# Two-layer graph network: the sum of a shared node row read back from memory, and another order of VectorE's work in layer 0

## What was changed

The row shared by two groups is no longer added by a second matmul from the sums of the group before, which stood in `zsum`. SyncE stores group g, waits for the store, and loads one row, at group g+1's first node, into partition 127 of `zrow` (now two buffers); the one-hot `place` sends slot 127 to node row 0 (the `mask` sets its column to 0), so one matmul adds it. The projection fills only slots 0 to 126. The carry one-hot and its operation go. SyncE now stores before it loads the next group. In layer 0, x, y and z are summed in one reduction instead of two adds; VectorE's preparation is split: `place` behind the first pair, the one-hot `sel` and its products behind the fourth pair, after the sum, and then the block's base. In layer 1 the one-hot stays behind the first pair and its products behind the second.

```diff
@@ -92,7 +92,7 @@
     def __init__(self, n, ea, attrs):
         self.n, self.ea, self.attrs = n, ea, attrs
         self.deep = n == 0
-        self.dots = 3 if n == 0 else 2
+        self.dots = 2
         self.ea_counts = 16
         self.func = ACT.Gelu_apprx_tanh if n == 0 else ACT.Silu
...
@@ -293,11 +293,12 @@
         prod = sb("prod", [P, 2, 2, PN])
         sel = sb("sel", [P, 2, TILES, NB, SLOTS])
         rel = sb("rel", [P, TILES])
+        slot_first = sb("slot_first", [P, 1])
         slot_col = sb("slot_col", [P, 1])
         place = sb("place", [P, UNROLL, P])
-        carry = sb("carry", [P, UNROLL, P])
+        mask = sb("mask", [P, 1])
         zA1, zA2, zB = (sb(n, [P, P]) for n in ("zA1", "zA2", "zB"))
-        zrow = sb("zrow", [P, ZW])
+        zrow = sb("zrow", [P, 2, ZW])
         zsum = sb("zsum", [P, UNROLL, ZW])
         earlier = sb("earlier", [P, P])
...
@@ -420,10 +421,14 @@
                 row = sp.value_load(bases[0:1, g.at()], min_val=0, max_val=N_NODES)
                 sp.wait_ge(e["zsum"], g.times(1, 1))
                 sp.sem_inc(e["tick"], 1)
-                if g.has(-1):
-                    sp.wait_ge(e["stored"], g.times(16, 0))
-                    sp.sem_inc(e["tick"], 1)
                 sp.dma_start(acc_dram[L.n][bass.ds(row, P), :], zsum[:, g.b, :]).then_inc(e["stored"], 16)
+
+            def load_carry(g):
+
+                row = sp.value_load(bases[0:1, g.at()], min_val=0, max_val=N_NODES)
+                sp.wait_ge(e["stored"], g.times(16, 0))
+                sp.sem_inc(e["tick"], 1)
+                sp.dma_start(zrow[P - 1:P, g.b % 2, :], acc_dram[L.n][bass.ds(row, 1), :]).then_inc(e["carried"], 16)
             def body(g):
                 b = g.b
...
@@ -431,15 +436,19 @@
                     sp.wait_ge(e["prods"], g.times(PAIRS, -PAIRS * (UNROLL - 1)))
                     sp.sem_inc(e["tick"], 1)
+                if g.j is not None or g.c >= STORE_LAG:
+                    store(g.plus(-STORE_LAG))
                 load_group(sp, L, g.at(), b, e["loaded"][b], e["ea_in"][b])
+                if g.j is None and g.c == 0:
+                    sp.dma_start(zrow[P - 1:P, 0, :], zeros[P - 1:P, 0:ZW]).then_inc(e["carried"], 16)
+                if g.j is not None or g.c >= STORE_LAG:
+                    load_carry(g.plus(1 - STORE_LAG))
                 if L.deep and g.j is None and g.c == UNROLL:
                     load_attr_b(sp)
                     sp.wait_ge(n0["base"], CHUNKS)
                 if L.deep and g.j is None and UNROLL <= g.c < UNROLL + CHUNKS // 2:
                     store_base(sp, 2 * (g.c - UNROLL))
                     store_base(sp, 2 * (g.c - UNROLL) + 1)
-                if g.j is not None or g.c >= STORE_LAG:
-                    store(g.plus(-STORE_LAG))
                 blk = block_at(g, LATE, 3)
                 if blk:
                     load_block(sp, L.n, blk)
...
@@ -453,6 +462,8 @@
                     load_own(sp, blk)
             for c in range(GROUPS - STORE_LAG, GROUPS):
                 store(G(None, c))
+                if c + 1 < GROUPS:
+                    load_carry(G(None, c + 1))
                 if c == GROUPS - UNROLL + READY - UNROLL - 1:
                     sp.wait_ge(e["stored"], 16 * (c + 1))
...
@@ -698,7 +709,10 @@
                 act.wait_ge(e["projected"], g.times(1, 1))
                 if g.has(-1):
                     act.wait_ge(e["combined"], g.times(1, 0))
-                nc.scalar.activation(zrow[:, :], z_ps[:, 0:ZW], ACT.Copy).then_inc(e["z"], 1)
+                used = pairs_of(g) * 2 * SLOTS if last_group(g) else P - 1
+                if used < P - 1:
+                    nc.scalar.activation(zrow[used:P - 1, g.b % 2, :], zeros[used:P - 1, 0:ZW], ACT.Copy)
+                nc.scalar.activation(zrow[0:used, g.b % 2, :], z_ps[0:used, 0:ZW], ACT.Copy).then_inc(e["z"], 1)
             def zsums(g):
...
@@ -941,11 +955,8 @@
             def combine(g):
                 pe.wait_ge(e["z"], g.times(1, 1))
-                rows = slice(0, pairs_of(g) * 2 * SLOTS)
-                last = mm(z_ps[:, 0:ZW], place[rows, g.b, :], zrow[rows, :], True, not g.has(-1))
-                if g.has(-1):
-                    last = mm(z_ps[:, 0:ZW], carry[:, g.b, :], zsum[:, (g.b - 1) % UNROLL, :], False, True)
-                last.then_inc(e["combined"], 1)
+                pe.wait_ge(e["carried"], g.times(16, 16))
+                mm(z_ps[:, 0:ZW], place[:, g.b, :], zrow[:, g.b % 2, :]).then_inc(e["combined"], 1)
             def body(g):
                 for q in range(pairs_of(g)):
...
@@ -1187,15 +1192,16 @@
                     if g.has(-UNROLL):
                         dve.wait_ge(e["combined"], g.times(1, -(UNROLL - 1)))
-                    window, window_before = (
-                        (bases[:, (g.c + k):(g.c + k) + 1] if g.j is None else bases[:, bass.ds(g.j * UNROLL + (g.c + k), 1)])
-                        for k in (0, -1 if g.has(-1) else 0))
+                    window = bases[:, g.c:g.c + 1] if g.j is None else bases[:, bass.ds(g.j * UNROLL + g.c, 1)]
                     step(nc.vector.tensor_tensor(rel[:, :], ints[:, b, TILES:2 * TILES],
                                                  ints[:, b, 2 * TILES:3 * TILES], ALU.subtract))
-                    step(nc.vector.scalar_tensor_tensor(out=slot_col[:, :], in0=ints[:, b, 3 * TILES:NI],
+                    step(nc.vector.scalar_tensor_tensor(out=slot_first[:, :], in0=ints[:, b, 3 * TILES:NI],
                                                         scalar=c_(C_PMOD, 1), in1=window, op0=ALU.add, op1=ALU.subtract))
-                    step(nc.vector.scalar_tensor_tensor(out=carry[:, b, 0:1], in0=window, scalar=c_(C_PART, 1),
-                                                        in1=window_before, op0=ALU.subtract, op1=ALU.is_equal))
+                    own(2)
+                    step(nc.vector.tensor_tensor(slot_col[:, :], slot_first[:, :], mask[:, :], ALU.mult))
+                    own(3)
+                    step(nc.vector.tensor_scalar(place[:, b, :], c_(C_SLOT, P), slot_col[:, 0:1], None, ALU.is_equal))
+                elif part == 1:
                     own(1)
                     if not L.deep:
                         dve.wait_ge(e["y"], g.times(1, 1))
...
@@ -1203,10 +1209,8 @@
                     step(nc.vector.tensor_tensor(
                         sel[:, d, :, NB - 1, :], rel[:, :].unsqueeze(2).to_broadcast([P, TILES, SLOTS]),
                         slots.unsqueeze(1).to_broadcast([P, TILES, SLOTS]), ALU.is_equal))
-                    own(2)
-                    step(nc.vector.tensor_scalar(place[:, b, :], c_(C_SLOT, P), slot_col[:, 0:1], None, ALU.is_equal))
                 else:
-                    own(4)
+                    own(5)
                     step(nc.vector.tensor_tensor(
                         sel[:, d, :, 0:NB - 1, :],
                         sel[:, d, :, NB - 1, :].unsqueeze(2).to_broadcast([P, TILES, NB - 1, SLOTS]),
...
@@ -1220,8 +1224,7 @@
                     vector_times_y(gath[:, g.b], ysb[:, g.b] if L.deep else y_ps).then_inc(e["dots"], 1)
                 else:
                     dve.wait_ge(e["dots"], g.times(L.dots, k))
-                    add = sum_xyz if not L.deep else sum_xy if k == 1 else sum_z
-                    add(dots[:, g.b % 2]).then_inc(e["dots"], 1)
+                    sum_xyz(dots[:, g.b % 2]).then_inc(e["dots"], 1)
             def body(g):
                 after = g.plus(1)
...
@@ -1229,12 +1232,19 @@
                     prods(g, q)
                     if g.has(1):
-                        if q < 2:
-                            prep(after, q)
-                        else:
-                            dot(after, q - 2)
+                        if q == 0:
+                            prep(after, 0)
+                        if q == 0 and not L.deep:
+                            prep(after, 1)
+                        if q == 1 and not L.deep:
+                            prep(after, 2)
+                        if q == 2:
+                            dot(after, 0)
+                        if q == 3:
+                            dot(after, 1)
                         if q == 3 and L.deep:
-                            dot(after, 2)
+                            prep(after, 1)
+                            prep(after, 2)
                     if q == 1:
                         blk = block_at(g, LATE, 1)
                         if blk:
...
@@ -1242,7 +1252,7 @@
                         blk = block_at(g, LATE, 3)
                         if blk:
                             block_invert(dve, L.n, blk)
-                    if q == 2 and L.deep:
+                    if q == 3 and L.deep:
                         for j in range(PAIR):
                             before = block_at(g, LATE + 1, 1 + j)
                             if before:
...
@@ -1369,7 +1377,6 @@
             nc.vector.memset(ones[:, :], 1.0)
             nc.vector.memset(tT2[:, :, :], 0.0)
```

(24 more changed lines are left out.)

## The program it belongs to

```python
def _L0_gnn_ref(...):
    f_s, f_v = _fctp_scalar_attr(xs, xv, Wl1_0, Wl1_1, a)          # node features, [N,64] and [N,32,3]
    sc_s, sc_v = _fctp_scalar_attr(xs, xv, Wsc0, Wsc1, a)
    h = jax.nn.gelu(edge_scalar_attr @ Wfc1 / np.sqrt(8.0))
    h = jax.nn.gelu(h @ Wfc2 / np.sqrt(64.0))
    w = h @ Wfc3 / np.sqrt(64.0)                                   # per edge: w0, w1 (64), w2, w3 (32)
    gs = f_s[edge_src]; gv = f_v[edge_src]                         # gathered rows of the source nodes
    mid0 = w0 * gs * y0[:, None]
    mid1 = w3 * jnp.einsum('euc,ec->eu', gv, y1) * INV_SQRT3
    mid2 = (w1 * gs)[:, :, None] * y1[:, None, :]
    mid3 = w2[:, :, None] * gv * y0[:, None, None]
    seg = lambda x: jax.ops.segment_sum(x, edge_dst, num_segments=N) * inv
    ...
    alpha = mid_s @ Wa * (a / np.sqrt(96.0))[:, None]
    res_s = sc_s + alpha * (mid_s @ Wl2_s ...); res_v = sc_v + alpha * (mid_v @ Wl2_v ...)
# layer 1 is the same in form: one hidden layer with silu, 16 edge attributes, no alpha
x = _layernorm(x + _L0_gnn_ref(x, ..., src, dst))                  # 12500 nodes, 160 features
x = _layernorm(x + _L1_gnn_ref(x, ..., src, dst))                  # 200000 edges, sorted by dst
```

## Where the time went without the edit

| what | value |
|---|---|
| time, median of 3 runs | 4132.89 us (4130.15 to 4133.42) |
| profiled execution: time, span | 4128.08 us, 4126.3 us |
| busy in the span: TensorE, GpSimd, VectorE, ScalarE | 3947.7, 3035.6, 2778.7, 1690.0 us |
| chain that ended last | PE 52%, POOL 30%, issue 13%, DMA 3% |
| gathers (L521) | 3128, mean 959 ns; before them 960.8 us of issue |
| layer 0, VectorE's two adds for the dot product (L1071, L1077) | mean 413 and 429 ns |
| layer 0, one-hot and its four products (L1203, L1210) | mean 284 and 680 ns |
| layer 0, block of nodes: base (L1146, L1154), moments (L1123 to L1130) | 0.54 us a half block; about 1.1 us |
| block load from the stored sums (`rows_in<-acc`, 161 KB) | median 2.2 us to landing |

### Its profile

The page is one execution under the profiler, slowest core; times in us unless marked ns, Lnnn a source line. Parts: engine busy times, 40 slices in busy tenths (PEclk is TensorE's granted clock), DMA queues, the critical chain, the costliest instruction groups (busy, mean ns, idle before and its releaser), DMA issues.

```text
span 4126.3 us, 87508 instructions
## 1 busy us (share of the span) xinstructions
PE 3947.7 (96%) x21590; PEld 2935.0 (71%) x21590; DVE 2778.7 (67%) x9225; ACT 1690.0 (41%) x4698; POOL 3035.6 (74%) x3146
## 2 busy tenths in 40 slices
PE   6999999999999999999989999999999999999998
PEld 4677777777777777777767677677667677777766
DVE  3566767676667777676746666676666667666666
ACT  4244444444444444444433343333334333333433
POOL 3777777777777777777747777777777777777775
PEclk9899999999999999999978999998999999998998
DMA  7533333333333333333323333333333333333332
GB/s 271 154 90 94 88 93 88 93 90 92 89 91 89 91 90 91 90 91 93 88 69 85 93 91 92 92 89 94 89 92 92 91 93 90 93 89 92 93 90 77
DMA packets 388021, 396.28 MB, mean 96 GB/s; under 512 B 187072, under 2 KB 320704, under 8 KB 387968
## 3 DMA queue, kind: packets, MB, share of 16 engines
q0 software_dynamic: 150144, 256.45, 24.7%
q1 hardware_dynamic: 220976, 112.64, 10.8%
q10 hardware_dynamic: 16848, 26.60, 1.7%
HBM read 330.94 MB, written 64.43 MB: 96 GB/s over the span
## 4 chain that ended last, share of the span: by engine, by line
PE 52%; POOL 30%; issue 13%; DMA 3%; DVE 1%; ACT 1%; POOLq 0%; ACTq 0%; SPq 0%; DVEq 0%
PE bank L838 52%; POOL gath L521 30%; DMA gath<-f,ints 2%; DMA xT<-in_xT 1%; DMA ysb<-in_y 0%; ACT two L813 0%; PE bank L860 0%; DMA f<-two 0%; DVE dots L1074 0%; PE bank L861 0%; DVE prod L1088 0%; DVE prod L1082 0%; DVE prod L1085 0%; DVE stats L1123 0%; POOLq L144 0%
## 5 line engine op out<-in xcount | busy, mean ns | idle before, releaser
L521 POOL DMA_INDIRECT gath<-f,ints x3128 | 2999.6, 959 | 997.1 <-issue 960.8
L838 PEld LDWEIGHTS bank<-sel,prod 128*128 128x128 f32 x12512 | 1692.5, 198 | 634.1 <-DVE prod L1088 195.7
L838 PE MATMUL bank<-sel,prod 128*128 128x64 f32 x12512 | 1646.2, 276 | 124.3 <-DVE prod L1088 107.4
L838 PE MATMUL bank<-weights,h 128*128 128x384 f32 x3128 | 1393.6, 529 | 0.0
L1082 DVE TENSOR_TENSOR prod<-bank,gath 128x256 f32<-128x256 f32 x1564 | 661.5, 423 | 742.3 <-PE bank L838 714.5
L838 PEld LDWEIGHTS bank<-weights,h 128*128 128x128 f32 x3128 | 514.7, 197 | 361.4 <-issue 245.8
L708 ACT ACTIVATE zsum<-bank 128x161 f32<-128x161 f32 x392 | 120.0, 306 | 1110.2 <-PE bank L838 1093.4
L1085 DVE TENSOR_TENSOR prod<-bank,gath 128x192 f32<-128x192 f32 x1564 | 542.2, 347 | 0.0
L610 ACT ACTIVATE h<-bank 128x512 f32<-128x512 f32 x588 | 351.2, 597 | 432.8 <-PE bank L838 424.6
L838 PE MATMUL bank<-ea,weights 32*128 32x512 f32 x784 | 451.5, 656 | 7.6 <-DMA ea<-in_ea 4.6
L603 ACT ACTIVATE zA<-bank 64x128 f32<-64x128 f32 x1568 | 427.5, 273 | 23.3
(11 more groups left out here) (82 smaller groups left out, 2821.7 us busy)
## 6 DMA issues: line engine op xcount, KB each, us to landing
gath<-f,ints POOLq DMA_INDIRECT x3128, 2.9
acc<-zsum SPq DMA_DIRECT2D x392, 80.5 KB
rows_in<-acc SPq DMA_DIRECT2D x98, 161.0 KB, 2.2
ea<-in_ea SPq DMA_DIRECT2D x196, 64.0 KB
xn<-in_x SPq DMA_DIRECT2D x14, 560.0 KB, 5.0
f<-two ACTq DMA_DIRECT2D x14, 560.0 KB, 5.5
base<-base SPq DMA_DIRECT2D x14, 560.0 KB, 4.3
xT<-base SPq DMA_DIRECT2D x49, 160.0 KB, 3.1
```

The source lines that it names most:

```text
L521: nc.gpsimd.indirect_dma_start(g_out, None, f_dram[l][:, :], bass.IndirectOffsetOnAxis(ap=idx, axis=0)).then_inc(done, 16)
L838: return nc.tensor.matmul(out, lhsT, rhs, start=start, stop=stop)
```

## Timing with the edit

New time over old: 1.0632, so slower.

The changed kernel takes 4389.32 us (median of 4 runs, 4386.35 to 4405.2) against 4131.52 us before; ratio 1.0632, 95% interval 1.0619 to 1.0646. The forecast was 4110 us.

What follows compares the result with a forecast made beforehand. Layer 0 was taken as bound by TensorE (10.18 us per group) down to GpSimd's 10.0, layer 1 by GpSimd. 4133 - 28 (layer 0's groups) + 5 (layers' ends) = 4110 us, range 4094 to 4136.

Steps and rivals of the forecast that it cites:

- layer 0 is bound by TensorE and pays down to 10.0 us per group: Layer 0: TensorE limits at about 10.18 us per group; removing its work pays only down to GpSimd's 10.0 us.
- the forecast gain of 28 us: Layer 0: 10.03 to 10.05 us per group expected against 10.18, about 0.15 times 196 groups.
- the carry's matmul is worth 0.27 us of TensorE time: Every group: without the carry matmul pair, 0.27 us goes and layer 0's TensorE work falls to about 9.9 us.
- the load of the stored row lands long before it is needed: Every group: store and load end within some 6 us of about 10, some 4 us before the row is needed.
- The forecast of 5 us for the layers' ends: Each layer's last group waits for a store and a load in turn: 2 to 3 us more, 5 in all.
- VectorE's longer chain lets TensorE wait some 0.4 us in one group of four: Layer 0, after a group with block work: TensorE waits some 0.4 us for VectorE's products, 0.1 us per group.
- the slack of 1.18 us: Layer 0, group with block work: VectorE's products end at 2098.14 us, TensorE needs them at 2099.32.
- The way to the other side: Layer 0: new waits open TensorE gaps, clock falls towards 0.94, kernel about 4145 us; slower by over 0.2% given 0.10.
- its own 9.9 us of work: Layer 0: TensorE's work per group without the carry matmul pair, taking over 10.2 us at the lower clock.

## Looking back

### Why the prediction was wrong

**The main cause.** VectorE's new order in layer 0 makes the whole loss: with the old order and the rest of the change the kernel took 4130.72 us, with the new order alone 4446.53. In it, the block's base, an operation of VectorE that was moved behind the fourth pair, held up ScalarE. ScalarE's scaled copy of the same PSUM bank waits for it; in the timeline ScalarE idled 1.56 us, the next block's table load (1.28 us) and root followed, and the evacuation that TensorE needs ended late: TensorE idle for 1.79 us. With only the base put back behind the third pair the kernel took 4141.85 us instead of 4389.32. With the base left where the change puts it, and only ScalarE's copy freed from waiting for it, it took 4176.15 us: 213 of the 258 us hang on ScalarE's wait.

**Why two short gaps cost that much.** The gaps alone are about a quarter of it: TensorE idled 67 us more in 1600 us of layer 0. Behind them its granted clock fell to 0.50; eight matmuls took 1.97 us instead of 1.00, and the mean clock was 0.89, worth some 181 us in that stretch. With matmuls of no use put in both gaps TensorE was busy 1599.81 of 1600 us, the clock stayed at 1.00, and the kernel took 4219.23 us, 170 us less with more work. The Trainium skill, "TensorE: Matmul & The Clock Gate", section "What's actually happening", says that a monitor sets the rate by how busy TensorE has been and that it knows only half and full rate; the trace agrees, 0.50 and 1.00.

**The two gaps act together.** The other gap is TensorE's wait of about 1 us for VectorE's products, one group earlier in the block. In the changed kernel 311 of the 362 us at half rate began at that one, and only 51 behind the 1.79 us. Yet with ScalarE freed from its wait, the gap of about 1 us still stood 38 times and only 44 us were at half rate; with matmuls in that gap alone, and the 1.79 us left in every block, 256 us were at half rate and the kernel took 4378.27 us. With VectorE's new order and the carry matmul kept, the gap for VectorE was only 0.7 us, and 348 us at half rate began at the gap through ScalarE, 1.5 us. So ScalarE's wait costs more than the time right behind it: without it the clock seldom falls behind the other gap either. Why is not shown by any run here.

**Step by step.**

- That layer 0 is bound by TensorE and pays down to 10.0 us per group: wrong, the floor was mis-sized. It took layer 1's gather of 947 ns for layer 0, where the trace had 969 ns, and with 0.305 us of issue eight of these take 10.2 us: just what a group took. GpSimd left no room. With the carry change alone a group took 10.20 us and the kernel 4130.72 us, no change. So the forecast gain of 28 us was not to be had.
- That the carry's matmul is worth 0.27 us of TensorE time: right. In VectorE's new order, where TensorE was the limit, the kernel took 4446.53 us with the carry matmul and 4389.32 without: 0.29 us per group.
- That the load of the stored row lands long before it is needed: right in the steady state. With the carry change alone TensorE waited for no load; between 400 and 2000 us each was issued at least 4.6 us before the matmul that needs it. The forecast of 5 us for the layers' ends isn't resolved: from the start of the last gather to the end it is 30.6 us before, 32.5 after, 35.7 with the carry change alone.
- That VectorE's longer chain lets TensorE wait some 0.4 us in one group of four: the mechanism was right, the size was not. The forecast put 1.3 us of added work before the products, but its own rows give 1.68: 0.18 for the sum, 0.28 for the one-hot, 0.68 for its products, 0.54 for base. Less the slack of 1.18 us, and with TensorE 0.27 us earlier, that is a wait of 0.77 us. In the trace one-hot, products and base took 1.71 us, and TensorE waited 0.99 us. With ScalarE's wait out of the way this gap was left, 0.97 us, and with it 45 us of loss (4176.15 against 4130.72 for the carry change alone).
- The step that failed, and cost most, is one that the forecast put at nothing: it followed the block's base on VectorE only, and not to ScalarE, whose copy waits for it. In the changed kernel ScalarE idled 1.56 us for it and TensorE 1.79 us behind ScalarE. That ScalarE's evacuation ended only 0.18 us before TensorE's matmuls started was in the trace before the change.
- The way to the other side was named rightly, gaps in TensorE and then a lower clock, but at 0.94 and 4145 us. Even at 0.94 its own 9.9 us of work take 10.5 us per group, some 70 us more than before in 196 groups; the clock went to 0.89. A slower kernel was given one chance in ten.

### What to carry to other kernels

Before an operation moves, list every engine that waits for it, also the one that only waits for its turn at the same PSUM bank, and read each one's slack. A wait of TensorE is priced with its clock: the 67 us of added idle time here came with 362 us at half rate. Before a gain is booked down to another engine's pace, take that engine's duration from the same stage.

### What the runs showed of the hardware that was not expected

- The clock falls behind short gaps in a TensorE that is otherwise busy, and not behind each. In the changed kernel a gap of 0.99 us, ending at 1530.06 us, was followed by 12 us at 0.50. In the next block (four groups) the gap at the same place was 0.90 us, ending at 1577.86, and the clock stayed up; behind that block's gap of 1.79 us, ending at 1590.11, it fell. By stretch, with TensorE's busy time first and its clock third from the end:

```profile
1577.00:1589.00 12.00, 10.45 (x56) 7.34 (x56) 8.83 (x31) 4.13 (x10) 9.26 (x10) 1.00 0.34 82
1590.00:1603.00 13.00, 12.89 (x69) 10.13 (x70) 6.59 (x20) 7.16 (x19) 8.33 (x10) 0.87 0.30 70
```

  Gaps of 0.8 to 0.9 us in 30 blocks, with only the base put back, left the mean clock at 1.00. Matmuls in both gaps, whose result nobody reads, held it at 1.00 too, for 0.89.
- A gather's time on GpSimd depends on the stage: 946 to 947 ns in layer 1, 969 (before) to 993 (matmuls in the first gap) in layer 0. From 1000 to 1300 us before, 37 of 237 gathers took over 1.02 us; from 3000 to 3300 us, in layer 1, it is 2 of 240. Of the 29 that overlap the second add of the dot product, with two operands from SBUF, 22 are long, but of the 45 beside the `sel` products none is, and with the base put back 21 of 36 beside those. In the Trainium skill, "SBUF — State Buffer", section "SBUF: two separate sides", VectorE and GpSimd share a pair of ports as an exclusive lock, which a VectorE operation with two inputs from SBUF can take against a GpSimd operation that reads SBUF. The 22 of 29 would fit it; the others leave the cause open, and no run here isolates it.
- Before its gap of 1.79 us TensorE waits for several things. The profile named VectorE's products, which had ended 2.6 us earlier; the ScalarE evacuation, which ended 0.19 us before the matmuls started, was the real one, as the run that freed ScalarE showed: the gap closed.
